# A perceiver layer with cross-attention on one core: the score maximum folded by VectorE block transposes, and the context rows' high part cast by ScalarE

### What is the reference?

```
q = layernorm(x) @ Wq                               # 16 heads of 64
kv = (layernorm(ctx) * ln_g + ln_b) @ Wkv           # ctx: 16 x 1601 x 256
sim = q k^T * 64**-0.5
x = x + softmax(sim) v @ Wo                         # cross-attention: the stage that matters here
x = x + causal self-attention(layernorm(x))
x = x + mixture of 8 experts, top 2 (layernorm(x))
```

### Which lines change?

The fold of the maximum leaves TensorE. In slot KT+1 VectorE transposes `top` in blocks of 32x32 into `limit` and reduces each block over its 32 columns, which gives 16 values per partition; ScalarE copies those of partitions 32 to 127 beside those of partitions 0 to 31 (three copies). In slot KT+2 VectorE reduces the four, and ScalarE copies the result to the other three groups of 32 partitions. In slot KT+3 VectorE transposes it, each value read 32 times, into `limit`, which line 958 now reads from SBUF in place of `misc` in PSUM. The PSUM tile `misc` is gone. Apart from this, the cast of the normalised rows into `ch` moves from VectorE to ScalarE, in the same slots, before the drain in ScalarE's step.

```diff
+SQ = 32
...
-        top_col_s = sb("top_col_s", [P, 4], F32)
+        tops = sb("tops", [P, 4, UQ // SQ], F32)
+        highest = sb("highest", [P, UQ // SQ], F32)
+        limit = sb("limit", [P, 2, UQ], F32)
...
-        misc = ps("misc", [P, 2, 4, P])
...
@@ tensor
-                    if (f := k.unit(KT + 1)):
-                        r, u = f
-                        pe.wait_ge(maxed, (KT - 1) * (unit(r, u) + 1))
-                        wait(pe, shifted, KT * (unit(r, u) - 1))
-                        for q in range(4):
-                            m = pe.transpose(misc[:, u, q, :], top[:, q * P:(q + 1) * P], ident[:, :])
-                        m.then_inc(top_turned, 1)
-                    if (f := k.unit(KT + 3)):
-                        r, u = f
-                        pe.wait_ge(top_col, unit(r, u) + 1)
-                        for q in range(4):
-                            m = pe.transpose(misc[:, u, q, :], top_col_s[:, q:q + 1].broadcast_to([P, P]), ident[:, :])
-                        m.then_inc(top_spread, 1)
@@ scalar, between the normalisation (906) and the score copy (918)
+                    if (f := k.unit(KT + 1)):
+                        r, u = f
+                        act.wait_ge(top_folded, unit(r, u) + 1)
+                        for n in range(1, 4):
+                            act.activation(tops[0:SQ, n, :], tops[n * SQ:(n + 1) * SQ, 0, :], ACT.Copy).then_inc(top_brought, 1)
+                    if (f := k.unit(KT + 2)):
+                        r, u = f
+                        act.wait_ge(top_col, unit(r, u) + 1)
+                        for n in range(1, 4):
+                            act.activation(highest[n * SQ:(n + 1) * SQ, :], highest[0:SQ, :], ACT.Copy).then_inc(top_shared, 1)
@@ scalar, after the th copy (928)
+                    for n, t in k.context(at_rows):
+                        m = rows(t)
+                        wait(act, c_norm, tile(n - 1, t) + 1)
+                        wait(act, multiplied, slot(n - 1, 1, t) + 1)
+                        act.activation(ch[0:m, t, 1:DIM], nrm[0:m, t, 1:DIM], ACT.Copy).then_inc(r_high, 1)
@@ vector, at the start of its step
+                    if (f := k.unit(KT + 1)):
+                        r, u = f
+                        v.wait_ge(maxed, (KT - 1) * (unit(r, u) + 1))
+                        wait(v, shifted, KT * (unit(r, u) - 1))
+                        v.transpose(limit[:, u], top[:, :]).then_inc(top_turned, 1)
+                        v.wait_ge(top_turned, unit(r, u) + 1)
+                        wait(v, top_col, unit(r, u))
+                        v.tensor_reduce(tops[:, 0, :], limit[:, u].rearrange("p (j i) -> p j i", i=SQ), AX_X, ALU.max
+                                        ).then_inc(top_folded, 1)
                     if (f := k.unit(KT + 2)):
                         r, u = f
-                        v.wait_ge(top_turned, unit(r, u) + 1)
+                        v.wait_ge(top_folded, unit(r, u) + 1)
+                        v.wait_ge(top_brought, 3 * (unit(r, u) + 1))
                         wait(v, top_spread, unit(r, u))
-                        v.tensor_reduce(top_col_s[:, :], misc[:, u], AX_X, ALU.max).then_inc(top_col, 1)
+                        v.tensor_reduce(highest[0:SQ, :], tops[0:SQ, :, :].rearrange("p n j -> p j n"), AX_X, ALU.max
+                                        ).then_inc(top_col, 1)
+                    if (f := k.unit(KT + 3)):
+                        r, u = f
+                        v.wait_ge(top_col, unit(r, u) + 1)
+                        v.wait_ge(top_shared, 3 * (unit(r, u) + 1))
+                        v.wait_ge(top_folded, unit(r, u) + 1)
+                        v.transpose(limit[:, u].rearrange("p (j i) -> p j i", i=SQ),
+                                    highest[:, :].unsqueeze(2).broadcast_to([P, UQ // SQ, SQ])).then_inc(top_spread, 1)
...
-                        v.tensor_tensor(s[0:n, u, t, :], s[0:n, u, t, :], misc[0:n, u], ALU.subtract
+                        v.tensor_tensor(s[0:n, u, t, :], s[0:n, u, t, :], limit[0:n, u], ALU.subtract
...
-                    for n, t in k.context(at_rows):
-                        m = rows(t)
-                        wait(v, c_norm, tile(n - 1, t) + 1)
-                        wait(v, multiplied, slot(n - 1, 1, t) + 1)
-                        v.tensor_copy(ch[0:m, t, 1:DIM], nrm[0:m, t, 1:DIM]).then_inc(r_high, 1)
```

More of the change, by code:

```diff
@@ L699, in attend @@
         scored, copied, maxed = sem("scored"), sem("copied"), sem("maxed")
-        top_turned, top_col, top_spread = sem("top_turned"), sem("top_col"), sem("top_spread")
+        top_turned, top_folded, top_brought, top_col, top_shared, top_spread = (
+            sem("top_turned"), sem("top_folded"), sem("top_brought"), sem("top_col"), sem("top_shared"), sem("top_spread"))
         shifted, expd, p_high, p_low = sem("shifted"), sem("expd"), sem("p_high"), sem("p_low")
```

### Where does the old version spend its time?

One profiled execution on the slowest core, in us unless ns is written; L12 is line 12 of the kernel. 1 busy time (PEld: TensorE's weight loads), 2 busy tenths in 40 slices (PEclk: granted clock), 3 DMA queues, 4 the chain that ended last, 5 costly groups with the idle time before them and its releaser, 6 DMA issues. The chain is left out here.

```text
span 1774.0 us, 32001 instructions
## 1 busy us (share of the span) xinstructions
PE 1672.3 (94%) x9230; PEld 1381.8 (78%) x9230; DVE 1471.5 (83%) x2944; ACT 1238.8 (70%) x2238; POOL 198.9 (11%) x190
## 2 busy tenths in 40 slices
PE   6899999999999999999999999999989549999995
PEld 4678888888888888888888888887556339999995
DVE  6799999899999999899998999888546548888882
ACT  4677877878778787777877877876425336777772
POOL 0000000000000000000000000004002251223222
PEclk9999999999999999999999999999999869999997
DMA  7822231222312222222222223011751067777751
GB/s 280 315 70 80 64 92 56 75 78 65 89 56 82 74 80 77 65 79 73 77 71 80 64 78 108 26 36 60 257 183 71 31 216 223 226 206 229 225 168 21
DMA packets 178722, 199.82 MB, mean 113 GB/s; under 512 B 23504, under 2 KB 138464, under 8 KB 178656
## 3 DMA queue, kind: packets, MB, share of 16 engines
q1 hardware_dynamic: 173568, 192.94, 34.8%
q0 software_dynamic: 5088, 6.07, 2.1%
HBM read 153.98 MB, written 44.99 MB: 112 GB/s over the span
## 5 line engine op out<-in xcount | busy, mean ns | idle before, releaser
L918 ACT ACTIVATE s<-score,rnow 128x512 f32<-128x512 f32 (+1 forms) x416 | 286.8, 689 | 248.5 <-PE score L147 244.3
L145 PE MATMUL score<-qsh,tl 128*128 128x512 f32 (+1 forms) x832 | 331.7, 399 | 7.2 <-DVE tl L995 5.7
L146 PE MATMUL score<-qsl,th 128*128 128x512 f32 (+1 forms) x832 | 326.3, 392 | 0.0
L145 PE MATMUL acc<-ph,cl 128*128 128x512 f32 (+1 forms) x832 | 324.7, 390 | 1.4 <-DVE pl L964 1.4
L147 PE MATMUL score<-qsh,th 128*128 128x512 f32 (+1 forms) x832 | 325.9, 392 | 0.0
L146 PE MATMUL acc<-pl,ch 128*128 128x512 f32 (+1 forms) x832 | 324.3, 390 | 0.0
L147 PE MATMUL acc<-ph,ch 128*128 128x512 f32 (+1 forms) x832 | 324.1, 390 | 0.0
L958 DVE TENSOR_TENSOR s<-s,misc 128x512 f32<-128x512 f32 (+1 forms) x416 | 281.2, 676 | 9.3 <-PE misc L869 8.0
L964 DVE TENSOR_TENSOR pl<-s,ph 128x512 fp32r<-128x512 f32 (+1 forms) x416 | 286.0, 688 | 2.1 <-ACT ph L896 1.9
L896 ACT ACTIVATE ph<-s 128x512 fp32r<-128x512 f32 (+1 forms) x416 | 259.1, 623 | 6.3 <-PE acc L147 6.1
L901 ACT ACTIVATE s<-s 128x512 f32<-128x512 f32 (+1 forms) x416 | 258.5, 621 | 2.4 <-DVE s L958 2.4
(11 more groups left out here) (251 smaller groups left out, 2910.1 us busy)
## 6 DMA issues: line engine op xcount, KB each, us to landing
raw<-in_ctx_in SPq DMA_DIRECT2D x192, 128.0 KB, 2.1
turned<-in_turned_in SPq DMA_DIRECT2D x48, 512.0 KB, 3.7
wr<-in_W SPq DMA_DIRECT2D x45, 512.0 KB, 5.3
queries_scratch<-stage SPq DMA_DIRECT2D x32, 512.0 KB, 3.8
qr<-queries_scratch SPq DMA_DIRECT2D x64, 256.0 KB, 3.5
outputs_scratch<-o SPq DMA_DIRECT2D x64, 256.0 KB, 2.9
at<-outputs_scratch SPq DMA_DIRECT2D x16, 1024.0 KB, 8.1
wr<-in_Wg SPq DMA_DIRECT2D x15, 1024.0 KB, 7.1
```

Source lines behind the costliest of these rows:

```text
L145: pe.matmul(out, wl, mh, start=first, stop=False, **more)
L146: pe.matmul(out, wh, ml, start=False, stop=False, **more)
L918: act.activation(s[0:n, u, t, :], score[0:n, slot(0, u, t) % 2, :], ACT.Copy, scale=rnow[0:n, t:t + 1]).then_inc(copied, 1)
```

### What were the times without the change?

| | us |
|---|---|
| median of 3 runs (1774.0 to 1775.4) | 1774.45 |
| the profiled execution, its own time | 1775.78 |
| span of its profile | 1774.0 |
| PE, DVE, ACT busy in the span | 1672.3, 1471.5, 1238.8 |
| first score matmul of the attention loop | 77.48 |
| last start of a matmul into acc by line 147 | 1254.6 |

### What was expected?

TensorE was taken to bound the attention loop. Removing its transposes saves 29.1 us, less 1.5 at the loop's start, so 27.6 off the 1774.45 median gives 1747 us; range 1743 to 1754, running on to 1758.

### What happened to the run time?

Change in run time: -1.5%.

The changed kernel takes 1748.05 us in the median of four runs (1747.08 to 1751.79), against 1774.93 for the kernel before beside it. The ratio is 0.985, 95% interval 0.9831 to 0.9869. The forecast was 1747.0, in a range of 1743 to 1758. So time and sign were right; of the terms behind them the large one was right, and the two small ones, at the ends of the loop, were not, as the table shows. Times are read from the two profiled executions, at the starts of TensorE's instructions of line 145.

The account below looks back on a forecast made before the run.

Parts of the forecast that it names:

- the large one: Attention loop: transposes leaving TensorE's queue take 62 x 0.47 = 29.1 us off the path.
- the two small ones: Loop's ends: 1.5 us lost at the start (0 to 3), 0 at the last unit (-1 to +1).
- TensorE bounds, a set of transposes costs 0.47 us: Steady loop: TensorE never waits; without four sets of 0.47 us a batch falls from 72.86 to 70.98 us.
- VectorE's new work: Per batch: from 66.9 to 67.2 us, with block transposes at 0.75 and 0.62 and the small reduction at 0.13.
- Rival (b): VectorE: block transposes at four passes, 2.3 us each, make it the bound; 1786 us or more, chance 0.08.
- ScalarE's new work: Per batch: from 56.2 to 61.5 to 62.6 us, by 4.0 for casts and 1.3 to 2.4 for small copies.
- The handovers: Slots KT+2 and KT+3: VectorE waits 0 to 0.5 us for ScalarE's copies, covered by 1.9 us per unit.
- Rival (a): VectorE's wait for ScalarE grows to 2.65 us per unit, giving back 24 us: 1771; chance of 1756 to 1771: 0.12.
- The cast's part: Cast into ch moved to ScalarE: VectorE loses 2.7 us per batch, ScalarE gains 4.0; no gain in time.
- The start of the loop: From 103.3 to 125 us ScalarE bounds; six more row copies (1.8) and small ones (0.7) lose 1.5 us, 0 to 3.
- The end of the loop: Last unit's chain: TensorE's transposes traded for ScalarE's copies behind the same acc matmuls, 0 us, ends -1 and +1.
- The total: Whole kernel: 29.1 - 1.5 = 27.6 us saved, so 1747 us in the median.

Follow-up runs that it names:

- fold_only: Changed kernel with the cast into ch back on VectorE, so only the fold of the maximum moved: 1753.95 us, ratio 0.9882 to the kernel before.
- the last pair: Two kernels with normalisation behind the score copy and limit in PSUM, cast into ch on ScalarE or on VectorE: 1747.37 and 1747.69 us.
- norm_behind: Changed kernel with ScalarE's normalisation of the next batch's rows moved behind the score copy of its slot: 1746.65 us, a single time.
- limit_psum: Changed kernel with limit in PSUM, where misc was, in place of SBUF: 1749.86 us, a single time.
- idle_transposes: Changed kernel with TensorE again making eight transposes per unit, of the identity, read by nobody and behind no wait: 1781.47 us, ratio 1.003.
- extra2: Changed kernel with two more block transposes of 512 columns per unit on VectorE: 1755.96 us, a single time.
- extra6: Changed kernel with six more block transposes of 512 columns per unit on VectorE, each waiting for the one before: 1856.24 us, a single time.
- cast_only: Kernel before with the cast into ch on ScalarE and nothing else changed: 1776.82 us, ratio 1.0011.
- norm_root: Changed kernel with normalisation behind the score copy, and the moments and GpSimd's root one slot earlier: 1752.06 us, a single time.
- best: Changed kernel with normalisation behind the score copy and limit in PSUM together: 1747.37 us, ratio 0.9843 to the kernel before.
- best_cast_dve: Changed kernel with normalisation behind the score copy, limit in PSUM, and the cast into ch left on VectorE: 1747.69 us, ratio 0.9844.

### Why was the prediction right, point by point?

- **TensorE bounds, a set of transposes costs 0.47 us.** Right. 60 sets lie between the first acc and the last score matmul and make 28.2; measured 28.3. The batch was put at 70.98 and took 70.97. Putting the sets back cost 28.8 in the loop, 28.0 of it in that stretch. The other two of the 62 belong to the end of the loop, and see there.
- **VectorE's new work.** Put at 67.2 us per batch, busy for 67.7. The transposes were put at one pass and lasted 0.70 and 0.71. The small reduction took 0.25, not 0.13. Rival (b), the slow transpose, is gone; its threshold of 2.1 us per transpose comes out nearer 1.9, as 1.4 us per unit and not 1.9 are spare (0.7 + (1.4 + 0.94) / 2, as 0.94 per unit is the gain).
- **ScalarE's new work.** Put at 61.5 to 62.6, busy for 63.2. The casts cost 0.41, like th. A small copy lasts 0.21 and three take 0.69 together, so they do not overlap as rnow and its successor do: 2.8 us per batch, above my upper end. It stayed covered.
- **The handovers.** I put VectorE's wait at 0 to 0.5 us per unit. It was (13.2 + 3.4 + 14.0) / 30, about 1.0, and more behind the score copies. It cost nothing, for the reason given, and fold_only shows that half the reason was missing: such waits shrink when the engine is later. Rival (a), which priced them as demand, was built on the same mistake.
- **The cast's part.** I counted it as room on VectorE and gave it no gain. Right within what can be told: alone it brings nothing, and with the fold some 1 us in the loop (0.9 in fold_only, 2.3 in the last pair with 1.3 of it from the start).
- **The start of the loop.** This step failed in cause and was short in size. I had ScalarE bounding there, with six casts and the small copies more, at 1.5 us: it was 2.5, and norm_behind, with the same work, takes all of it away; the work itself can have cost 0.9 at most. What was missing is the queue: small copies and score copy behind a normalisation that waits 2.9 us for GpSimd, and the clock, which cost some 1.4 us behind it.
- **The end of the loop.** Put at 0 with ends of -1 and +1, measured +0.9. The miss is larger than that, because two of the 62 sets in the sum are those of the last unit and stand here: the sum had this stretch 0.9 shorter, so it missed by 1.8. limit_psum takes 1.4 of the 1.8 away (36.3 us in place of 37.7). That the shift costs nothing more when it reads SBUF in place of PSUM failed: it holds for the steady part (median of the shift 0.682 us, with limit in PSUM 0.677), and not beside GpSimd's subtraction in the weights for `project_out` (line 826).
- **The total.** 27.6 predicted and 27.6 between the profiled executions is partly luck: the loop gave 24.9, short by 1.0 at its start and 1.8 at its end, and 2.7 came from the stage behind it, which I had not put into the sum and which scatters by some 8 us from profile to profile.

### What carries over to other kernels?

When one engine's queue is full, price what leaves it by the distance between the starts of its instructions, and do not add the waits of the other engines to their demand; how much of them is spare shows when work is added. Here 1.4 us more per unit was free, and of 4.4 us three quarters showed in the time. At the start and end of a pipeline look at what is queued behind a wait for a slow engine: 0.7 us of small copies behind it cost 2.5. And when an operand moves from PSUM to SBUF, look for GpSimd work beside it.

### What the hardware did that I had not expected

- Near 104 us, the granted clock fell to 0.50 in the lowest window of 2 us in the kernels in which TensorE had been idle for 2.4 us or more (changed kernel 2.96 and again 2.95, fold_only and idle_transposes 2.4, limit_psum and extra2 2.9, extra6 5.6); in those with idle times of at most 1.5 us there (kernel before, cast_only, norm_behind, norm_root, best, best_cast_dve) it stayed at 1.00. At the loop's end an idle time of 2.48 to 2.51 us stands in six profiles. In three the clock stayed at 1.00 (changed kernel twice, fold_only), and in three it fell, to 0.50 to 0.55 in the lowest window of 2 us (norm_behind, norm_root, idle_transposes). So the same idle time ended both ways.
- At the first score matmul, behind 5 us of idle time, the clock stayed at 0.50 for a shorter time in four profiles than in nine, which makes 1 us: 0.72 against 0.50 in the second window of 2 us (best and kernel before).
- A VectorE pass over two SBUF tiles lasted 2.91 us beside GpSimd's subtraction over SBUF tiles, and 0.68 otherwise; with one tile in PSUM it was 0.67 beside the same work.
- Three ScalarE copies of 32x16 took 0.69 us together, although a 128x13 copy lets its successor start after 0.11.
